# Own rows and records taken by turns in the gram stage of a graph network

## The chip, the cores and the metric

The kernel runs on one core of a Trainium2 chip. The metric is the device time of one execution in microseconds (us); lower is better. Three runs of the kernel before gave 4874.37, 4877.97 and 4884.68 us, with a median of 4877.97 us. A separate profiled execution took 4880.16 us, of which its trace covers a span of 4878.4 us.

## The reference

The reference runs two graph layers over 50,000 nodes with 256 features each and 25,000 edges. `N` is the number of nodes.

```python
def _gcn_conv(h, W, b, src, dst, norm):
    h = h @ W
    msg = h[src] * norm[:, None]
    out = jax.ops.segment_sum(msg, dst, num_segments=N)
    return out + b

h = _bn(_gcn_conv(x, W1, b1, src, dst, norm), g1, be1)   # three of these, batch norm over nodes
h = _bn(_gcn_conv(h, W2, b2, src, dst, norm), g2, be2)
h = _bn(_gcn_conv(h, W3, b3, src, dst, norm), g3, be3)
x = _layernorm(x + h, axis=-1)
# second layer: three sparse hops, spmm(v) = segment_sum(edge_val[:, None] * v[edge_col], edge_row)
X = jnp.stack([x] + hops, axis=2)
out = _layernorm(x + jnp.einsum('nik,iok->no', X, weight), axis=-1)
```

The batch norms need the mean and the variance of every feature over all nodes. The kernel gets them from gram matrices, that is from sums over nodes of x times x transposed.

## The kernel before

The kernel is a chain of blocks. Each block ends with a barrier of all engines, so nothing of the next block starts before the last engine of this one is done. In order they are: loading, counting the degrees, a rank block (it sorts the edges by source), the gram stage (`node_gram_block`), three passes over the edges (`a_pass`), a second sort of the edges, norms, dense, and three hops. The change lies in the gram stage alone.

The gram stage walks over all nodes in 98 groups (`GROUPS`) of 512 rows. Four buffers (`B`) hold a group each. For every group SyncE (SP) issues a load of 128x1112 f32 from `in_xw` into `g_xr` (L679) and, two groups later, a store of the same buffer into the row table `l0_rows` (L668; the trace shows this table as `l_rows`). In between VectorE writes eight columns per row (L725), ScalarE makes a masked copy `g_xm` (L713, four a group), and TensorE adds the products to two PSUM tiles (L759). Before it issues the load of group g, SP waits until TensorE has used the buffer and until the store of group g-4 has landed (L678 is the second wait).

Two more jobs run in this stage beside the groups, because GpSimd (POOL) has nothing else to do in it:

- Own rows. For each of the 196 tiles of 128 edges, the rows of x at the edges' targets are collected into `own_rows`, which the first edge pass reads in order. The rank block has done 70 of the tiles (`OWN_RANK`); the gram stage does the other 126. POOL gathers a tile with an indirect DMA into one of seven buffers of `g_xo` (`R7`, L700), and SP stores it with `keep_own` (L672). POOL waits, before gather u, for the landing of store u-7 (`own_put`). SP waits, before store u, for the landing of gather u (`own_got`).
- Records. POOL scatters the sorted edge records with indirect DMAs into `sorted_rows` (L152), 128 records of four f32 each time. Of 196 such scatters the gram stage does 130 (`REC_GRAM`) and the second edge pass does 66. They wait for nothing within the stage. At its end POOL waits until all of them have landed (`records.end`).

SP is a queue with one order. What stands there behind a waiting `keep_own` (the next group's load, then a store) is issued only after it. Before the change, SP issues up to two `keep_own` a group, from group 3 on, and POOL issues first all 126 gathers and then the 130 record scatters.

The block after the gram stage starts on VectorE with a memset at L902.

Of the kernel before, what the change touches and what calls it, by code (L numbers as in the profile page):

```python
# [24 lines left out]
R7 = 7  # L25
ET = 196
NSLOT = ET * P
EI = ET // RING
GROUPS = 98
# [6 lines left out]
OWN_RANK = 70  # L36
REC_GRAM = 130
# [4 lines left out]
def build_program(nc, d):  # L42

    with ExitStack() as ctx:
        def sb(name, shape, dt=F32):
            return ctx.enter_context(nc.sbuf_tensor(name, shape, dt))
# [3 lines left out]
        def sem(name):  # L50
            in_use.append(nc.alloc_semaphore(name=name))
            return in_use[-1]
# [7 lines left out]
        def sems(name, n=RING):  # L60
            return [sem(f"{name}{k}") for k in range(n)]
# [27 lines left out]
        dstJ = sb("dstJ", [P, ET], I32)  # L89
# [68 lines left out]
        def run_beside(pool, guest, a=0, b=ET):  # L158

            guest.begin(pool)  # L160
            for u in range(a, b):
                guest.pool(pool, u)

        def edge_scatter(name):
            return Scatter(name, srows, NSLOT, rec, place)
# [476 lines left out]
        def node_gram_block():  # L642
            B = 4
            with ExitStack() as c2:
                def tmp(x, shape, dt=F32):
                    return c2.enter_context(nc.sbuf_tensor(f"g_{x}", shape, dt))
                xr, xm = tmp("xr", [P, B, 4, XH]), tmp("xm", [P, 2, 4, F])
                zero, tfull = tmp("zero", [P, XW]), tmp("tfull", [P, NT, 2])
                xo = tmp("xo", [P, R7, F])
                ti, t0, t1 = tmp("ti", [P, NT], I32), tmp("t0", [P, NT]), tmp("t1", [P, NT])  # L650
                pg = [c2.enter_context(nc.psum_tensor(f"g_p{k}", [P, XW], F32)) for k in range(2)]
                masked, cols_in, used, zr, out, tfl, known, chain = [sem(f"g_{x}") for x in ("masked", "cols", "used", "zr", "out", "tfl", "known", "chain")]
                x_in, stored = sems("g_in", B), sems("g_st", B)
                own_got, own_put = sems("g_og", R7), sems("g_op", R7)
                records = edge_scatter("zs")
                own = xown.rearrange("(u p) f -> u p f", p=P)
                xg = d["xw"].rearrange("(s p q) f -> s p (q f)", p=P, q=4)
                hg = hist[0:NPAD, :].rearrange("(s p q) f -> s p (q f)", p=P, q=4)
                free = "p q f -> p (q f)"
                with nc.Block() as block:  # L660
                    @block.sync
                    def _(sp):
                        sp.dma_start(tfull[:].rearrange("p (s q) c -> p s (q c)", q=4),
                                     table.rearrange("(s p q) c -> p s (q c)", p=P, q=4)).then_inc(tfl, 16)

                        def store(g):
                            sp.wait_ge(cols_in, g + 1)
                            sp.dma_start(hg[g], xr[:, g % B].rearrange(free)).then_inc(stored[g % B], 16)  # L668

                        def keep_own(u):  # L670
                            sp.wait_ge(own_got[u % R7], 16 * (u // R7) + 16)
                            sp.dma_start(own[OWN_RANK + u], xo[:, u % R7, :]).then_inc(own_put[u % R7], 16)  # L672

                        kept = 0
                        for g in range(GROUPS):
                            if g >= B:
                                sp.wait_ge(used, g - B + 1)
                                sp.wait_ge(stored[g % B], 16 * (g // B))  # L678
                            sp.dma_start(xr[:, g % B].rearrange(free), xg[g]).then_inc(x_in[g % B], 16)  # L679
                            if g >= 2:  # L680
                                store(g - 2)
                            while kept < ET - OWN_RANK and kept < 2 * g - 4:
                                keep_own(kept)
                                kept += 1
                        store(GROUPS - 2)
                        store(GROUPS - 1)
                        for u in range(kept, ET - OWN_RANK):
                            keep_own(u)
                        for b in range(B):
                            sp.wait_ge(stored[b], 16 * len(range(b, GROUPS, B)))  # L690
                        for r in range(R7):
                            sp.wait_ge(own_put[r], 16 * ((ET - OWN_RANK) // R7))

                    @block.gpsimd
                    def _(pool):
                        node_top = pool.to_reg(NPAD - 1)
                        for u in range(ET - OWN_RANK):
                            if u >= R7:
                                pool.wait_ge(own_put[u % R7], 16 * (u // R7))
                            pool.indirect_dma_start(xo[:, u % R7, :], None, d["x"], bass.IndirectOffsetOnAxis(ap=dstJ[:, OWN_RANK + u:OWN_RANK + u + 1], axis=0),  # L700
                                                    bounds_check=node_top, oob_is_err=False).then_inc(own_got[u % R7], 16)
                        run_beside(pool, records, 0, REC_GRAM)
                        records.end(pool, REC_GRAM)

                    @block.scalar
                    def _(act):
                        act.wait_ge(known, 1)
                        for g in range(GROUPS):
                            act.wait_ge(x_in[g % B], 16 * (g // B) + 16)
                            if g >= 2:  # L710
                                act.wait_ge(used, g - 1)
                            for q in range(4):
                                nc.scalar.activation(xm[:, g % 2, q, :], xr[:, g % B, q, 0:F], ACT.Copy, scale=nonU[:, 4 * g + q:4 * g + q + 1]).then_inc(masked, 1)  # L713

                    @block.vector
                    def _(dve):
                        v = nc.vector
                        link = linker(dve, chain)
                        v.memset(zero[:], 0.0).then_inc(zr, 1)
                        dve.wait_ge(tfl, 16)  # L720
                        v.tensor_scalar(nonU[:], tfull[:, :, 0], float(NPAD), None, ALU.is_lt).then_inc(known, 1)
                        dve.wait_ge(known, 1)
                        for g in range(GROUPS):
                            dve.wait_ge(x_in[g % B], 16 * (g // B) + 16)
                            v.tensor_copy(xr[:, g % B, :, SC:XH], tfull[:, 4 * g:4 * g + 4, :]).then_inc(cols_in, 1)  # L725

                        link(v.tensor_reduce(quad[:], nonU[:], AX.X, ALU.add))
                        link(v.tensor_copy(ti[:], sbase[:]))
                        link(v.tensor_scalar(ti[:], ti[:], 127, None, ALU.bitwise_and))
                        link(v.tensor_copy(t0[:], ti[:]))  # L730
                        link(v.tensor_tensor(t1[:], t0[:], sbase[:], ALU.subtract))
                        link(v.scalar_tensor_tensor(t0[:], t0[:], float(NPAD + P * (ET - 1)), t1[:], ALU.add, ALU.add))
                        link(v.tensor_scalar(t1[:], scnt[:], 0.0, None, ALU.is_gt))
                        link(v.tensor_tensor(zslot[:], t0[:], t1[:], ALU.mult))
                        dve.wait_ge(used, GROUPS + 1)
                        for k in range(2):
                            v.tensor_copy(gram[:, k, P * k:XW], pg[k][:, P * k:XW]).then_inc(out, 1)

                    @block.tensor
                    def _(pe):  # L740
                        pe.wait_ge(zr, 1)
                        open_gram(pe, pg, zero)
                        for g in range(GROUPS):
                            pe.wait_ge(masked, 4 * (g + 1))
                            for q in range(4):
                                last = pair_gram(pe, pg, xm[:, g % 2, q, :], xr[:, g % B, q, 0:XW])
                            last.then_inc(used, 1)
                        close_gram(pe, pg, zero).then_inc(used, 1)
# [1267 lines left out]
```

## Time and profile before

| | us |
|---|---|
| median of three runs | 4877.97 |
| profiled execution | 4880.16 |
| span of its trace | 4878.4 |
| PE busy | 3764.3 (77%) |
| DVE busy | 2395.4 (49%) |
| ACT busy | 1909.0 (39%) |
| POOL busy | 2387.8 (49%) |

The shares are averages over a dozen blocks with different limits. The gram stage is a tenth of the span: its first DMA is issued at 518.6 us and the next block's first instruction starts at 962.64 us. One slice of the page's second part is 122 us long, so the stage fills slices 5 to 8 and 0.3 of the slices on either side.

The profile's chain of work that ended last covers only the last kernel stages, the hops, and none of this stage. For this stage one therefore reads the windows, the waits and the order of time.

### The profile page before, as it was taken

Reading aid. Unit: us, or ns where it says so; the run is one execution under the profiler, and the core shown is the slowest. Engines: PE = TensorE matmul, PEld = TensorE weight load, DVE = VectorE, ACT = ScalarE, POOL = GpSimd, SP = SyncE. Lnnn points to the kernel's source line nnn. Section 1 sums busy time; section 2 is a strip of 40 time slices with the busy share of each in tenths; the row PEclk is TensorE's granted clock in tenths of the full one; section 3 lists DMA queues with packets and bytes.
Section 4 is the critical chain, followed back from the end, with each engine's and each line's share of the span. In section 5 each row is a group of like instructions: output and inputs, shape, how many; then the busy total and the mean of one; then the engine's idle time right before and its main releaser. Section 6 shows DMA issues by size and latency. Waiting matters only on the chain. (4 is left out here: it accounts for less than half of the span.)

```text
span 4878.4 us, 77306 instructions
## 1 busy us (share of the span) xinstructions
PE 3764.3 (77%) x17758; PEld 2893.8 (59%) x17758; DVE 2395.4 (49%) x11027; ACT 1909.0 (39%) x5298; POOL 2387.8 (49%) x2373
## 2 busy tenths in 40 slices
PE   3877677487677756664269999888799699999998
PEld 2233466366455645553147777666577588888887
DVE  4988200055433444444347777666577544444343
ACT  0055344233233312220016666666577533333332
POOL 0775446765477567773000000354455456666664
PEclk9799999799899978776569999999899899999999
DMA  3035899588677845553228888799788633333332
GB/s 119 12 45 162 301 401 367 175 255 251 178 211 214 239 128 150 146 136 93 93 86 279 281 282 286 243 270 267 208 256 254 189 110 115 113 115 114 115 115 86
DMA packets 634513, 910.26 MB, mean 187 GB/s; under 512 B 117777, under 2 KB 508480, under 8 KB 634170
## 3 DMA queue, kind: packets, MB, share of 16 engines
q1 hardware_dynamic: 526762, 683.53, 44.1%
q0 software_dynamic: 107424, 223.06, 17.1%
q8 instruction: 121, 1.98, 0.2%
q14 instruction: 206, 1.69, 0.1%
HBM read 602.91 MB, written 349.88 MB: 195 GB/s over the span
## 5 line engine op out<-in xcount | busy, mean ns | idle before, releaser
L1756 PE MATMUL h_pz<-l1w,h_xT 128*128 128x256 f32 x3136 | 723.7, 384 | 1.5 <-issue 1.5
L1061 PE MATMUL a_ps<-a_xs,a_mw 128*128 128x257 f32 x1176 | 454.8, 474 | 342.2 <-DVE a_mw L922 179.6
L1619 POOL DMA_INDIRECT h_xs<-z_rows,other x196 | 195.2, 996 | 1013.3 <-DVE h_xs L1826 833.7
L1756 PEld LDWEIGHTS h_pz<-l1w,h_xT 128*128 128x128 f32 x3136 | 580.1, 190 | 86.3 <-issue 1.9
L759 PEld LDWEIGHTS a_pg<-a_ty 128*128 128x128 f32 x2352 | 500.7, 214 | 101.4 <-ACT a_ty L894 5.1
L759 PE MATMUL a_pg<-a_ty 128*128 128x260 f32 (+1 forms) x2352 | 548.1, 360 | 3.8 <-ACT a_ty L894 3.8
L1619 POOL DMA_INDIRECT h_xs<-hop,idxh x392 | 396.7, 1012 | 215.6 <-PE h_ps L1775 137.4
L825 POOL DMA_INDIRECT a_xs<-l_rows,idx x392 | 398.4, 1016 | 155.7 <-issue 102.4
L1061 PEld LDWEIGHTS a_ps<-a_xs,a_mw 128*128 128x128 f32 x1176 | 202.8, 216 | 430.2 <-DVE a_mw L922 233.4
L1332 PE MATMUL z_pz<-hmap,z_xT 128*128 128x256 f32 x1568 | 421.4, 392 | 22.8 <-ACT z_xT L1382 22.2
L894 ACT ACTIVATE a_ty<-a_ty,dinv2rep 128x257 f32<-128x257 f32 x392 | 199.4, 509 | 546.7 <-DVE a_ty L935 281.9
L1541 PE MATMUL n_pz<-l1w,n_zT 128*128 128x256 f32 x1568 | 405.9, 382 | 0.0
L1775 PE MATMUL h_ps<-h_xs,h_mw 128*128 128x256 f32 x1176 | 355.3, 384 | 54.3 <-DMA h_xs<-hop,idxh 41.1
L935 DVE TENSOR_TENSOR a_ty<-a_ps,a_xd 128x257 f32<-128x257 f32 x392 | 167.4, 427 | 446.9 <-PE a_ps L1061 422.8
L759 PE MATMUL g_p<-g_xr,g_xm 128*128 128x260 f32 (+1 forms) x1568 | 291.0, 340 | 108.0 <-ACT g_xm L713 108.0
L1463 DVE TENSOR_TENSOR o_ln_t<-h_pz,h_zi 128x256 f32<-128x256 f32 x196 | 83.3, 425 | 557.4 <-PE h_pz L1756 557.4
L1707 ACT ACTIVATE h_xT<-h_pT 128x512 f32<-128x512 f32 x196 | 117.0, 597 | 600.7 <-PE h_pT L1766 600.7
L759 PEld LDWEIGHTS g_p<-g_xr,g_xm 128*128 128x128 f32 x1568 | 248.9, 193 | 150.2 <-ACT g_xm L713 125.2
L1624 POOL DMA_INDIRECT h_zi<-z_rows,dstJ x196 | 196.4, 1002 | 238.6 <-DVE o_ln_t L1463 237.4
L1332 PEld LDWEIGHTS z_pz<-hmap,z_xT 128*128 128x128 f32 x1568 | 269.5, 192 | 60.7 <-ACT z_xT L1382 35.4
L1541 PEld LDWEIGHTS n_pz<-l1w,n_zT 128*128 128x128 f32 x1568 | 269.5, 192 | 20.6
L152 POOL DMA_INDIRECT node_table<-tabv,sidx x196 | 198.2, 1011 | 169.0 <-POOLq L58 104.8
(445 smaller groups left out, 7816.3 us busy)
## 6 DMA issues: line engine op xcount, KB each, us to landing
g_xr<-in_xw SPq DMA_DIRECT2D x98, 556.0 KB
l_rows<-g_xr SPq DMA_DIRECT2D x98, 556.0 KB
l_rows<-a_ty SPq DMA_DIRECT2D x392, 139.0 KB
z_hin<-l_rows SPq DMA_DIRECT2D x98, 556.0 KB
z_rows<-z_o SPq DMA_DIRECT2D x98, 520.0 KB
a_xd<-l_rows SPq DMA_DIRECT2D x392, 128.5 KB
z_xin<-in_x SPq DMA_DIRECT2D x98, 512.0 KB
n_zin<-z_rows SPq DMA_DIRECT2D x392, 128.0 KB
```

The lines of the kernel that those rows point to most:

```text
L152: pool.indirect_dma_start(self.dest, bass.IndirectOffsetOnAxis(ap=self.index[:, u:u + 1], axis=0), self.values[:, u, :], None, bounds_chec ...
L759: last = pe.matmul(pg[k][:, P * k:XW], t[:, P * k:P * k + P], y[:, P * k:XW], start=False, stop=False)
L825: pool.indirect_dma_start(xs[:, r, :], None, table_of, bass.IndirectOffsetOnAxis(ap=idx[:, u:u + 1], axis=0), bounds_check=top, oob_is_err ...
L894: nc.scalar.activation(ty[:, r, 1, 0:W1], ty[:, r, 0, 0:W1], ACT.Copy, scale=scale[:, u:u + 1]).then_inc(yt_ready, 1)
L935: v.tensor_tensor(ty[:, r, 0, 0:W1], ps[u % RING][:, 0:W1], xd[:, r, 0:W1], ALU.add).then_inc(t_ready, 1)
L1061: pe.matmul(ps[u % RING][:, 0:W1], mw[:, u % RING, :], xs[:, r, 0:W1], start=True, stop=True).then_inc(ps_ready, 1)
L1332: pe.matmul(pz[n][:], xT[:, n, c, :], hmap[c][:], start=(c == 0), stop=False)
L1541: last = pe.matmul(self.pz[r % 2][:], self.zT[:, r, c, :], kept_w[0][:, c, :], start=(c == 0), stop=(c == 1))
L1619: pool.indirect_dma_start(xs[:, r, :], None, table_of, bass.IndirectOffsetOnAxis(ap=idx[:, u:u + 1], axis=0), bounds_check=top, oob_is_err ...
L1624: pool.indirect_dma_start(zi[:, u % RING, :], None, zrow, bass.IndirectOffsetOnAxis(ap=dstJ[:, u:u + 1], axis=0), bounds_check=node_top, o ...
L1756: last = pe.matmul(pz[u % 2][:], xT[:, r, c, :], kept_w[c // 2][:, c % 2, :], start=(c == 0), stop=(c == 7))
L1775: pe.matmul(ps[r][:], mw[:, r, :], xs[:, u % R7, 0:F], start=True, stop=True).then_inc(ps_ready, 1)
```

## The change

Two things change, both in `node_gram_block`.

On POOL, the two loops become one: for each of 130 turns it issues the gather of an own tile, while there are any, and then a record scatter. The waits of the gathers stay as they are. All numbers (126 gathers, 130 scatters, seven buffers) stay the same.

On SP, the rule for how many own rows have been stored by group g changes from 2g - 4 to 126 g / 98 - 6. The stores so run from group 5 to the last group, 9 in every 7 groups. At group 97 the count is 119, and the seven that are left are stored behind the last group's store.

```diff
@@ node_gram_block, SP
-                            while kept < ET - OWN_RANK and kept < 2 * g - 4:
+                            while kept < ET - OWN_RANK and kept * GROUPS < (ET - OWN_RANK) * g - 6 * GROUPS:
                                 keep_own(kept)
                                 kept += 1
@@ node_gram_block, POOL
                         node_top = pool.to_reg(NPAD - 1)
-                        for u in range(ET - OWN_RANK):
-                            if u >= R7:
-                                pool.wait_ge(own_put[u % R7], 16 * (u // R7))
-                            pool.indirect_dma_start(xo[:, u % R7, :], None, d["x"], bass.IndirectOffsetOnAxis(ap=dstJ[:, OWN_RANK + u:OWN_RANK + u + 1], axis=0),
-                                                    bounds_check=node_top, oob_is_err=False).then_inc(own_got[u % R7], 16)
-                        run_beside(pool, records, 0, REC_GRAM)
+                        records.begin(pool)
+                        for u in range(REC_GRAM):
+                            if u < ET - OWN_RANK:
+                                if u >= R7:
+                                    pool.wait_ge(own_put[u % R7], 16 * (u // R7))
+                                pool.indirect_dma_start(xo[:, u % R7, :], None, d["x"], bass.IndirectOffsetOnAxis(ap=dstJ[:, OWN_RANK + u:OWN_RANK + u + 1], axis=0),
+                                                        bounds_check=node_top, oob_is_err=False).then_inc(own_got[u % R7], 16)
+                            records.pool(pool, u)
                         records.end(pool, REC_GRAM)
```

The order on SP at the start of the stage, before (`g_xr` is a group's buffer, `l_rows` the row table, `g_xo` an own tile; "x2" is two in a row):

```order
L679 DMA g_xr<-in_xw 128x1112 x3
L668 DMA l_rows<-g_xr 128x1112
L679 DMA g_xr<-in_xw 128x1112
L668 DMA l_rows<-g_xr 128x1112
L672 DMA own_rows<-g_xo 128x256 x2
L679 DMA g_xr<-in_xw 128x1112
L668 DMA l_rows<-g_xr 128x1112
L672 DMA own_rows<-g_xo 128x256 x2
```

And the last groups on SP in the changed kernel, up to the end of the block:

```order
L672 DMA own_rows<-g_xo 128x256 x2
L679 DMA g_xr<-in_xw 128x1112
L668 DMA l_rows<-g_xr 128x1112
L672 DMA own_rows<-g_xo 128x256
L679 DMA g_xr<-in_xw 128x1112
L668 DMA l_rows<-g_xr 128x1112
L672 DMA own_rows<-g_xo 128x256
L668 DMA l_rows<-g_xr 128x1112 x2
L672 DMA own_rows<-g_xo 128x256 x7
L660 UNCONDITIONAL_BRANCH
```

Where there were two own stores a group up to group 65 and none behind it, there is now one or two in each group to the last, and seven behind the last store of a group.

On POOL the end of the stage before, where all the record scatters follow the last gather (`ss_op3` and its like are the names that the buffers' semaphores have from an earlier block):

```order
L700 DMA g_xo<-in_x,dstJ 128x256 [waits ss_op1]
L700 DMA g_xo<-in_x,dstJ 128x256 [waits ss_op2]
L700 DMA g_xo<-in_x,dstJ 128x256 [waits ss_op3]
L152 DMA sorted_rows<-rec,place 25088x4 x130
L660 UNCONDITIONAL_BRANCH [waits ss_op4]
```

The same place in the changed kernel (L702 is the gather of own rows there):

```order
L702 DMA g_xo<-in_x,dstJ 128x256 [waits ss_op1]
L152 DMA sorted_rows<-rec,place 25088x4
L702 DMA g_xo<-in_x,dstJ 128x256 [waits ss_op2]
L152 DMA sorted_rows<-rec,place 25088x4
L702 DMA g_xo<-in_x,dstJ 128x256 [waits ss_op3]
L152 DMA sorted_rows<-rec,place 25088x4 x5
L660 UNCONDITIONAL_BRANCH [waits ss_op4]
```

One scatter now stands between every two gathers, and five are left behind the last gather, where there were 130.

## Rows read from the trace of the kernel before

**Rows 1.** The page's second part: POOL, DMA share and GB/s by slices of 122 us.
```profile
POOL 0775446765477567773000000354455456666664
DMA  3035899588677845553228888799788633333332
GB/s 119 12 45 162 301 401 367 175 255 251 178 211 214 239 128 150 146 136 93 93 86 279 281 282 286 243 270 267 208 256 254 189 110 115 113 115 114 115 115 86
```

**Rows 2.** Order of time: start us, us, engine, line, operation, idle before it.
```profile
519.34 1.00 POOL L700 DMA_INDIRECT g_xo<-in_x,dstJ  x1 [14.28 <-POOLq L58]
...
531.49 0.17 DVE L725 COPY g_xr<-g_tfull 128x8 f32<-128x8 f32 x1 [1.95 <-DMA g_xr<-in_xw]
...
788.12 1.00 POOL L700 DMA_INDIRECT g_xo<-in_x,dstJ  x1 [1.83 <-DMA own_rows<-g_xo]
...
798.33 0.17 DVE L725 COPY g_xr<-g_tfull 128x8 f32<-128x8 f32 x1 [3.44 <-DMA g_xr<-in_xw]
...
909.99 0.33 SPq L679 DMA_DIRECT2D g_xr<-in_xw  x1
...
915.05 0.17 DVE L725 COPY g_xr<-g_tfull 128x8 f32<-128x8 f32 x1 [3.64 <-DMA g_xr<-in_xw]
...
920.49 0.63 DVE L737 COPY gram<-g_p 128x260 f32<-128x260 f32 x2 [1.41 <-PE g_p L764]
...
957.91 0.98 POOL L152 DMA_INDIRECT sorted_rows<-rec,place  x1 [0.30 <-issue]
962.64 0.28 DVE L902 MEMSET a_zero<- 128x260 f32 x1 [41.52 <-PEq L58]
```

**Rows 3.** Waits of POOL, 560 to 780 us.
```profile
POOL g_xo L700 <- DMA own_rows<-g_xo: 96.4, 53, 3.1
POOL g_xo L700 <- issue: 19.4, 54, 3.3
```

**Rows 4.** Waits of SP's queue, 560 to 780 us: total us, times, longest.
```profile
SPq L672 <- DMA g_xo<-in_x,dstJ: 75.4, 53, 2.4
SPq L678 <- DMA l_rows<-g_xr: 48.5, 48, 1.9
```

**Rows 5.** Windows: stretch, its us, busy time of each engine, granted clock, DMA share, GB/s.
```profile
560.00:780.00 220.00, 156.08 (x849) 133.00 (x848) 11.82 (x53) 90.29 (x212) 105.84 (x107) 0.99 1.03 402
800.00:910.00 110.00, 87.43 (x480) 74.62 (x480) 5.84 (x30) 51.06 (x121) 83.94 (x86) 1.00 0.97 316
925.00:955.00 30.00, 0.00 (x0) 0.00 (x0) 0.00 (x0) 0.00 (x0) 20.95 (x22) 0.50 0.02 1
...
535.00:555.00 20.00, 17.11 (x86) 15.08 (x86) 0.69 (x4) 7.73 (x19) 5.98 (x6) 0.85 0.92 311
```

**Rows 6.** Waits of SP's queue, 800 to 910 us.
```profile
SPq L678 <- DMA l_rows<-g_xr: 78.8, 30, 3.8
SPq L679 <- PE g_p L759: 0.7, 2, 0.4
```

**Rows 7.** Windows of the copies of L725 alone: DVE busy (count), clock, DMA share, GB/s.
```profile
560.00:780.00 220.00, 11.82 (x53) 0.99 1.03 402
798.00:915.00 117.00, 6.18 (x32) 1.00 0.97 315
```

**Rows 8.** DMA issues of 519 to 790 us, with KB (of 1024 bytes) each.
```profile
g_xr<-in_xw SPq DMA_DIRECT2D x65, 556.0 KB
l_rows<-g_xr SPq DMA_DIRECT2D x63, 556.0 KB
own_rows<-g_xo SPq DMA_DIRECT2D x123, 128.0 KB
```

**Rows 9.** Order of time on POOL in the second edge pass.
```profile
1450.25 1.00 POOL L825 DMA_INDIRECT a_xs<-l_rows,idx  x1 [0.30 <-issue]
1451.55 1.02 POOL L152 DMA_INDIRECT sorted_rows<-rec,place  x1 [0.30 <-issue]
1452.88 1.03 POOL L825 DMA_INDIRECT a_xs<-l_rows,idx  x1 [0.30 <-issue]
```

## The prediction

> **What bounds the stage now.** I read the page's slices first. The reader is to see that the stage begins with the busiest DMA stretch of the kernel (301 and 401 GB/s), that it thins out (367), and that the next slice falls to 175 while POOL goes on [rows 1]. The chain of waits says nothing here, since it covers only the hops, so I went on to the order of time. There the stage has a tail. The last group's load lands at 915.05 us, the gram matrix is copied out by 921.1 us (920.49 + 0.63), and then every engine but POOL stands still. POOL issues its last record scatter at 957.91, and the next block's first instruction starts at 962.64 [rows 2]. So POOL ends the stage, 41.5 us behind everything else. It ends it because it had nothing but gathers until 788.12 [rows 2], and 130 scatters at 0.98 us each, with 0.30 us ahead of each, take 166 us from there [rows 2].
>
> Next I asked why POOL took until 788 us for 126 gathers. It was held back: in 220 us it waited 96.4 us for stores of own rows to land [rows 3], and SP for its part waited 75.4 us for gathers [rows 4]. In the same stretch the DMA share is 1.03 and 402 GB/s move [rows 5]. So up to 790 us the stage is bound by the DMA engines. From 800 to 910 us there are no own rows, only groups and records. The DMA share is 0.97, but only 316 GB/s move [rows 5], and SP waits 78.8 of 110 us for a group's store to land [rows 6]. This part is not at the rate that the engines can do.
>
> The period of a group is read from the copies of L725, one a group. In the first part 53 in 220 us are 4.15 us a group, with two own tiles. In the second the copies of the last 33 groups lie between 798.33 and 915.05: 32 periods of 3.65 us, with no own tile [rows 2, 5, 7]. As a check on the first: a group moves 2 x 556 KB = 1.139 MB, and an own tile 2 x 128 KB = 0.262 MB (gathered and stored) [rows 8]. 1.139 + 2 x 0.262 = 1.663 MB in 4.15 us is 401 GB/s, the rate that the window has.
>
> **The change, part by part.** No instruction of work is added or taken away. 126 gathers, 126 own stores, 130 scatters and 196 transfers of groups stay. Two things move.
>
> *POOL's tail.* The scatters move beside the groups. POOL's whole issue time is 256 instructions x 1.33 us (a gather and a scatter by turns in the second edge pass start 1.30 and 1.33 us apart [rows 9]) = 340 us, which from 519.3 would end at 860, ahead of the last group. From there on POOL is paced by SP's own stores. Per group it needs 1.286 x 2.66 = 3.42 us, less than any period below, so it keeps up, with a ring of seven buffers as slack. What is left behind the last group is this. Let L be the landing of the last load. Own store 118 stands behind the load and the store that SP issues at L - 5.1 (915.05 - 909.99 [rows 2]), so it is issued at about L - 3.8. It lands some 5 us later, as a load takes 5.1, so at about L + 1.5. That frees the last gather. Five scatters follow it, and the last begins 1.3 x 5 = 6.5 us later, at L + 8. From the last scatter's start to the next block it took 962.64 - 957.91 = 4.7 us [rows 2]. That is L + 13. The other candidates are earlier: the gram copy ends at L + 6, as now. The last own stores are 7 x 128 KB, 2.3 us of DMA at 402 GB/s, behind a gather that lands near L + 5, so they are through by about L + 10. The tail from L to the next block is 47.6 us before (962.64 - 915.05) and 13 now, from 10 (gram copy and barrier alone) to 20 (if the last gather is freed one group and a half later). **Saved: 34.6 us, if L stays.**
>
> *The groups.* L now depends on the period with 1.286 own tiles and 1.33 scatters a group. Bounds:
> - At the full rate of the first part, 1.139 + 1.286 x 0.262 = 1.476 MB at 402 GB/s is 3.67 us. Records by themselves cost a DMA share of 0.02 over 30 us for 22 scatters, 0.03 us each [rows 5], so 0.04 a group. 3.71 us, which is also just above the 3.65 that a group takes without own tiles.
> - On a straight line between the two periods of the trace (3.65 with none, 4.15 with two) it is 3.97 us.
> - If the whole gap of the second part (3.65 less 1.139 MB at 402 GB/s, 2.83, is 0.82 us for 2.8 scatters a group, 0.29 us each) were the scatters' doing, it is 3.67 + 1.33 x 0.29 = 4.05 us.
>
> I take 3.83, between the first two. For the lower one speaks that the gap was there without a single scatter as well: from 535 to 555 us, with POOL's gathers just starting and no record under way, 311 GB/s moved [rows 5]. A slack queue is then what costs, and own tiles fill it. For the upper speaks that SP's wait for the store of four groups ago stays. The start loses about 4 us against the steady rate ((402 - 311)/402 x 20 us), and I keep that. L = 531.5 + 97 x 3.83 + 4 = 907. Before it was 915. **Saved: 8 us** (from 20 at 3.71 to -11 at 4.05).
>
> The Trainium skill (DMA: Bandwidth & Descriptors, Specifications) gives about 358 GB/s as the HBM limit of a core. By that rule the 144.6 MB of the stage would take 404 us however they are spread, and L could not come before 923 us. That is the outcome of rival 1, below, by another way. The trace does not agree, with 402 GB/s over 220 us [rows 5], so the rule adds nothing to that rival's chance. The same section says that transfers below 512 bytes make the DMA engine read, modify and write; a record is 16 bytes. It would stand behind the third bound; the stretch of scatters alone, at a share of 0.02 [rows 5], shows little of it.
>
> *Sum.* 34.6 + 8 = 42.6 us. The next block begins at 920 where it was at 962.64, and nothing in it depends on the order in which its inputs were written, so the rest moves up as it is. 4880.16 - 42.6 = 4837.6 us for the profiled execution. It stood 2.2 us above the median of the runs (4877.97), so against the median **4836 us** (4835.4, rounded).
>
> **Rivals.**
> 1. *The groups get no faster, or slower.* Own tiles and scatters beside each other cost as on the straight line or as in the third bound. L is then 920 (3.97, with the 4 us) to 928 (4.05). The stage ends at 933 to 941 and the time is 4848 to 4857. For it: the 316 GB/s stretch is exactly the one with scatters. Against it: 535 to 555 us. If the period even stays at the 4.15 of the first part, L = 938 and the next block begins at 951, 4866 us.
> 2. *The queue is full all the way.* 3.71 us, no loss at the start, a tail of 10: L = 891, next block at 901, 4816 us. For it: share 1.03 over 220 us. Against it: fewer own tiles keep the queue less full than two did.
> 3. *The tail doesn't go.* If POOL falls behind (each of its waits for a store now also delays the scatter behind it), the scatters pile up behind the last group as before. 96.4 us of waits in 220 speak for it. Against it, these waits came from SP's pace of two a group. To give the whole gain back POOL would have to take 3.4 us a pair instead of 2.66 ((957.9 - 519.3 - 5.3)/126 = 3.44). That is no change, 4870 to 4886 us.
> 4. *Slower: SP stands behind gathers.* SP issues an own store only after its gather has landed, and the next group's load and store stand behind it. A gather is now issued behind a scatter, up to 1.3 us later. SP waited 75.4/53 = 1.42 us per wait already [rows 4]. If each of 1.286 own stores a group waited as long on top of the 3.65 us of a group, the period would be 5.5 us, L would be 1069, the next block would begin at 1082, and the kernel would be about 119 us slower, near 4997 us. It decides from 0.56 us per own store (a period of 4.37, at which the next block begins 10 us later than now). Against it: seven buffers at 1.286 a group turn over in 5.4 groups, some 20 us, where at two a group it was 3.5 groups, 14.5 us. A gather has 6 us more to land.
>
> **How the numbers follow.** Forecast, 4824 to 4846 us: 0.50. Rival 1: 0.33, of which 0.05 above 4858. Rival 2, below 4824: 0.10. Rival 3: 0.03. Rival 4: 0.04. The range of 4816 to 4858 takes in the tail's 10 to 20 us and the periods from 3.71 to 4.05, and leaves out about 0.15. The forecast's own range is 4824 to 4846. What a measurement can tell from no change is 0.2%, 10 us. Faster by more than that is 0.50 + 0.33 + 0.10 less 0.01, so 0.92; within it 0.04; slower 0.04.
>
> **What would show it.** In the changed kernel's trace the last scatter should begin within about 10 us of the last copy of L725, and the next block's memset about 13 us behind that copy. Copies of L725 over the middle of the stage should be 3.7 to 3.95 us apart, and GB/s in the page's slices even, at 375 to 400 rather than 401, 367, 175. SP's waits for gathers should nearly vanish. The forecast is wrong if the period is above 3.95 (rival 1), if POOL still issues scatters one behind another after 920 us (rival 3), or if SP's largest wait is for gathers (rival 4).

## The result and the profile after

The changed kernel was timed twice against the one before, each time in six of its runs. The first time it took 4862.15 us (median, 4859.60 to 4867.49) against 4877.77 us, a ratio of 0.9967 with a 95% interval of 0.9954 to 0.9979. The second time it took 4845.94 us against 4872.00 us, a ratio of 0.9945 (0.9930 to 0.9960). It is faster, by 16 and by 26 us. The forecast was 42 us, 4836 us, with a range of 4816 to 4858, and the first result lies 4 us above it.

The page of the changed kernel, first line and three lines of the slices:

```profile
span 4861.0 us, 77306 instructions
...
POOL 0775566665477477772000000355455456666664
...
DMA  4035899888688655543238888899788633333332
GB/s 123 10 45 161 289 364 368 279 252 251 173 213 216 201 151 150 146 134 97 72 112 281 280 282 284 242 269 272 204 252 246 188 113 114 114 115 114 115 115 85
```

Slices 6 to 8 answer to 401, 367, 175 of [rows 1]. The traffic is even now, as the change says, but it is even at 364 and 368 GB/s, where the forecast wanted 375 to 400. The slice behind the stage is fuller, 279 against 175, because the idle tail is gone from it.

The end of the stage, in order of time (start us, us, engine, line):

```profile
907.61 0.59 SPq L668 DMA_DIRECT2D l_rows<-g_xr  x1
...
917.69 0.24 DVE L727 COPY g_xr<-g_tfull 128x8 f32<-128x8 f32 x1 [3.61 <-DMA g_xr<-in_xw]
...
918.33 6.87 SPq L672 DMA_DIRECT2D own_rows<-g_xo  x7
...
919.58 1.02 POOL L702 DMA_INDIRECT g_xo<-in_x,dstJ  x1 [0.32 <-DMA own_rows<-g_xo]
...
923.13 0.63 DVE L739 COPY gram<-g_p 128x260 f32<-128x260 f32 x2 [1.36 <-PE g_p L766]
...
926.23 0.98 POOL L152 DMA_INDIRECT sorted_rows<-rec,place  x1 [0.30 <-issue]
934.06 0.28 DVE L904 MEMSET a_zero<- 128x260 f32 x1 [10.30 <-PEq L58]
```

This answers to [rows 2]. The reader is to see two things. POOL's last scatter now begins 8.5 us behind the last load's landing (926.23 - 917.69), where it was 42.9 us behind, so the tail went as forecast. But that landing is at 917.69, later than the 915.05 of before, where the forecast had it at 907.

The groups over the steady part, and all that SP waited for in it (windows of L727: us, DVE busy and count, clock, DMA share, GB/s; then waits: total us, times, longest):

```profile
560.00:900.00 340.00, 17.16 (x84) 0.98 1.02 365
```

```profile
SPq L678 <- DMA l_rows<-g_xr: 177.7, 74, 3.4
```

84 copies in 340 us are 4.05 us a group, and from the first landing (530.0) to the last it is 3.997. The waits are those of 560 to 860 us. SP no longer waits for gathers at all, where it waited 75.4 us in [rows 4]. It now waits for one thing, the landing of the store of four groups ago, as in [rows 6].

### The profile page after: what moved, and what is told of

The parts are those of the page before. It is cut to its first block and busy times, and to the rows that moved or that the text cites. A ratio compares the mean times of both kernels' runs of the same rounds, so it can differ in the third digit from the quotient of the medians.

```text
span 4861.0 us, 77306 instructions
## 1 busy us (share of the span) xinstructions
PE 3766.6 (77%) x17758; PEld 2896.3 (60%) x17758; DVE 2391.0 (49%) x11027; ACT 1908.1 (39%) x5298; POOL 2392.9 (49%) x2373
```

## The experiments

In these, "period" is the time from the first group's landing to the last one's, over 97. The kernel before has (915.05 - 531.49)/97 = 3.954, in two parts of 4.15 and 3.65. Two theories were put up. Theory A: four buffers can't keep the DMA queue full, so that a group takes about 3.65 us even with nothing beside it, and each own tile adds about 0.25 us. Theory B: a scatter beside the stream takes 0.29 us from it. In the cuts of code, a line of three dots stands for lines left out.

**Scatters beside the groups alone, then groups alone (e1_records_first).**

```diff
-while kept < ET - OWN_RANK and kept < 2 * g - 4:
+while kept < ET - OWN_RANK and kept < 0:
...
+run_beside(pool, records, 0, REC_GRAM)
+pool.wait_ge(used, GROUPS + 1)
 for u in range(ET - OWN_RANK):        # the gathers
...
-run_beside(pool, records, 0, REC_GRAM)
```

> All 130 record scatters go first (done some 167 us into the gram stage), and own rows are gathered and stored only after the last group, so the stage has two stretches: groups with 2.8 scatters each, then groups with nothing beside them. The kernel is some 100 us longer for the own rows at the end. Theory A (a stream of groups with nothing to fill its queue has a period of about 3.65 us by itself, and own rows add about 0.25 us each; scatters cost nothing): both stretches have a period of 3.6 to 3.7 us. Theory B (a scatter takes 0.29 us from the stream beside it): 3.65 us with scatters, 2.8 to 2.95 us without.

Windows with every engine (PE, PEld, DVE, ACT, POOL busy and count; clock, DMA share, GB/s), first with scatters and then without:

```profile
560.00:680.00 120.00, 93.40 (x515) 80.09 (x516) 6.86 (x32) 55.58 (x131) 86.76 (x89) 1.00 0.98 308
700.00:860.00 160.00, 130.28 (x716) 112.08 (x715) 7.59 (x44) 74.98 (x176) 0.00 (x0) 0.99 0.96 317
```

The period over all is 3.61 us. The two stretches differ by 3% in GB/s, 3.70 us a group (1.139 MB at 308 GB/s) against 3.59, with POOL's column at 89 scatters and at none. Theory A holds for the stream with no own rows, and theory B is out: the 316 GB/s of [rows 5] were not the scatters' doing. The 0.11 us between the two stretches, for 2.7 scatters a group, is 0.04 us each. Beside groups alone a scatter so costs little more than the 0.03 us of the forecast. The run took 4958.5 us, with the own rows behind the groups.

**Six group buffers in the kernel before (e9_before_six).** One line, `B = 6` for `B = 4`.

> The kernel before with six group buffers and nothing else changed: all gathers first at two a group, then all scatters. Theory A (depth only helps where POOL's tail doesn't set the end): the groups without own rows go down from 3.65 to about 2.95 us, the last load lands near 890, but POOL's 130 scatters start at 785 to 790 as before and end at 955, so the next block starts within 5 us of where it was and the kernel gains nothing (within 10 us of before). If depth helps by itself, 20 us or more.

```profile
560.00:780.00 220.00, 155.74 (x846) 132.82 (x847) 10.74 (x53) 89.38 (x211) 105.56 (x106) 0.99 1.03 399
800.00:870.00 70.00, 67.92 (x378) 58.43 (x377) 4.45 (x24) 39.77 (x94) 53.48 (x55) 1.00 1.02 387
```

```profile
952.96 0.28 DVE L902 MEMSET a_zero<- 128x260 f32 x1 [62.37 <-PEq L58]
```

With two own tiles a group nothing changes (399 GB/s against 402). In the stretch without own tiles, scatters beside it as before, 387 GB/s move instead of 316, a period of 2.94 us (1.139 MB at that rate) instead of 3.65. So the buffers were the bound of that stretch. And the kernel gains nothing from it, 4857.53 against 4861.30 us, ratio 0.999 (0.998 to 1.000). The groups are done earlier (last landing 884.5), and VectorE then sits idle for 62.37 us instead of 41.52 [rows 2], as POOL's tail still sets the end.

**SP's half of the change alone, twice (e2_sp_alone, e12_sp_alone_again).**

```diff
-while kept < ET - OWN_RANK and kept < 2 * g - 4:
+while kept < ET - OWN_RANK and kept * GROUPS < (ET - OWN_RANK) * g - 6 * GROUPS:
```

> Only SP's half of the change: own rows stored evenly, POOL gathers first and scatters after. Theory A: period 3.95 to 4.0 us, as in the changed kernel (4.00). Theory B: no scatter is beside the groups until POOL has its last gather, so 3.67 to 3.75 us, the last load landing near 895. In both, all 130 scatters are left to the end of the stage (166 us from about L), so the kernel is 110 to 130 us slower than before.

> SP's half alone a second time, for its period, on which the cost of a scatter beside the stream rests (4.00 with scatters in two profiles, 3.84 without in one). If the difference is real: 3.80 to 3.88 again. If it was chance: 3.95 or more.

The windows of L725 in the first run, and in the second:

```profile
560.00:890.00 330.00, 15.38 (x84) 0.98 1.02 380
```

```profile
560.00:890.00 330.00, 14.70 (x83) 0.99 1.02 376
```

The period is 3.84 and 3.88 us, between what the two theories gave; neither is right alone. So own rows evenly, with nothing else beside, come out near what the forecast took for the whole (3.83, and 3.87 with its 4 us at the start). The changed kernel has 4.00 in both of its profiles. Putting the scatters between the gathers therefore costs 0.12 to 0.16 us a group, 0.09 to 0.12 us a scatter. This is the price of the turns as a whole: a gather is then also issued later. The kernel took 4993.81 us, ratio 1.0263 (1.0246 to 1.0280), since the scatters follow the last group. The second time, in one run of each, it took 5017.99 us against 4881.53. Spreading the stores without interleaving POOL makes the kernel slower.

**POOL's half alone (e3_pool_alone).** The changed kernel with `kept < 2 * g - 4` put back.

> Only POOL's half of the change: gathers and scatters by turns, SP stores two own rows a group from group 3. POOL's pair takes 2.66 us, so it can feed 1.5 own rows a group of 4 us, and SP asks for two: SP will wait for gathers. Theory A: 126 own rows at 2.66 us each are done near 860 us, in that stretch the period is twice 2.66, 5.3 us (64 groups), then 3.65: last load at about 519+340+34x3.65 = 983, slower than before by 30 to 40 us. Theory B the same start, then 2.85 us a group, last load near 955. If POOL's pace is not what binds, the last load lands near 915 as in both kernels and the tail is gone: a gain of 25 to 30 us.

```profile
600.00:800.00 200.00, 135.53 (x608) 114.47 (x608) 7.88 (x38) 63.97 (x151) 153.86 (x152) 0.86 0.95 316
```

```profile
SPq L672 <- DMA g_xo<-in_x,dstJ: 120.9, 70, 4.8
SPq L668 <- DVE g_xr L727: 2.2, 6, 0.5
```

Both are of 600 to 800 us. 38 groups in 200 us are 5.3 us each, which is two pairs of POOL's. SP stands 120.9 of 200 us behind gathers, and with it the next group's load. The last load lands at 971.2, where before it was 915.05. The kernel is a little slower: 4884.43 against 4869.03 us, ratio 1.0037 (1.0025 to 1.0050). It is the mechanism of the prediction's slower rival, and it is there when SP asks for two own rows a group, more than POOL can feed by turns. The tail between the last landing and the next block is only 7 us here, as everything else is long done.

**Six and eight buffers in the changed kernel (e4_six_buffers, e8_eight_buffers).** `B = 6` and `B = 8` for `B = 4`.

> The changed kernel with six group buffers instead of four: the load of group g waits for the store of group g-6. Theory A (the queue of transfers runs dry on some engines because only four groups may be under way): period down from 4.00 to about 3.7, the kernel 25 us or more faster than the changed one. Theory B (scatters beside the stream lengthen its transfers): period stays at 3.9 to 4.0, gain under 8 us.

> The changed kernel with eight group buffers. If six already keep the queue full: period 3.68 to 3.74, within 5 us of six buffers. If depth still counts: 3.6 or less.

Six buffers, windows of L727 and SP's waits, both of 560 to 860 us:

```profile
560.00:860.00 300.00, 15.10 (x80) 1.00 1.03 394
```

```profile
SPq L668 <- DVE g_xr L727: 147.4, 80, 3.1
SPq L679 <- PE g_p L761: 0.9, 4, 0.3
```

The wait for the old store (L678) is gone. SP waits at L668 for the landing of the group that it is to store. The period is 3.72 us with six buffers and 3.70 with eight, and the rate 394 and 395 GB/s. The times are 4822.37 us, ratio 0.9911 (0.9894 to 0.9927), and 4816.09 us, ratio 0.9885 (0.9865 to 0.9905). The two intervals overlap and the periods differ by 0.5%, so six are as good as eight. Against the changed kernel it is 17 to 28 us more (0.9911 is 43 us off 4869, less the 26 or 16).

**Scatters left out of the full queue (e6_sp_alone_six).** SP's half alone, with `B = 6`.

> Own rows evenly, no scatter beside the groups (they follow, as in the run of SP's half alone), but six group buffers. Asks whether a scatter beside the stream costs when the queue is deep. If it costs the DMA engines' own time, 0.03 us each: period 3.67 to 3.70 against 3.72 of six buffers with scatters. If it costs 0.12 us each whatever the depth: 3.55 to 3.60, which is below the 3.67 that 402 GB/s allow.

```profile
560.00:860.00 300.00, 14.16 (x81) 0.99 1.03 404
```

The period is (880.2 - 530.4)/97 = 3.61 us, against 3.72 with the scatters. That is 0.11 us a group, 0.08 a scatter, in a queue that is full, from one profile of either kernel. It lies at the edge of the second expectation and clear of the first, which took the 0.03 us of the stretch in which scatters ran alone [rows 5]. As in e2, the price is that of the turns as a whole. With the scatters behind the groups the run took 4966.53 us.

**A memset in the place of the scatter (e7_memset_turns).**

```diff
+nc.gpsimd.memset(scratch[:], 0.0).then_inc(filled, 1)     # 128x1024, in each turn
+pool.wait_ge(filled, u + 1)
-records.pool(pool, u)                                     # now behind all turns
```

> Four buffers, own rows evenly; POOL's turn is a gather and a memset of its own scratch tile of about 1 us in the place of the scatter, and the 130 scatters follow at the end (the kernel is some 120 us longer for it). The period was 3.84 with no scatter and 4.00 with them. Theory T (it is the transfers of the scatter that lengthen the period): about 3.84. Theory P (it is that the gathers come later, at POOL's pace of turns): about 4.00.

```profile
L732 DVE COPY g_xr<-g_tfull x98: 171/738/1747, 535.1 to 917.3; 128x8 f32<-128x8 f32 x98
```

```profile
707.47 1.00 POOL L704 DMA_INDIRECT g_xo<-in_x,dstJ  x1 [0.27 <-POOL g_scratch L706]
708.47 0.96 POOL L706 MEMSET g_scratch<- 128x1024 f32 x1
```

From 535.1 to 917.3 it is 3.94 us a group, between the two theories. The second number of the first row is the median of VectorE's copy, 738 ns instead of 173. That did not hold up SP, whose only wait from 560 to 860 us is for the landing of old stores:

```profile
SPq L680 <- DMA l_rows<-g_xr: 165.4, 76, 3.4
```

So turns with no transfer of a scatter in them lengthened the period too, by 0.06 to 0.10 us (3.94 against 3.88 and 3.84), and the transfers would be left with the rest, about 0.06 (4.00 less 3.94). This is one profile, and two profiles of one kernel differ by up to 0.04, so that both have a part is likely and the shares are not settled. The run took 5004.61 us, with the scatters behind the groups.

**The changed kernel again (e5_changed_again).**

> The changed kernel a second time, for its time against the one before and for a second profile. In the first pair of profiles the gram stage was 27 us shorter but the kernel only 17 us; the blocks behind the stage took 11 us longer. Theory A (the other blocks scatter by some 10 us between executions, whatever the gram stage does): the time from the next block to the end is nearer to the 3900 to 3916 us of the other profiles, and the gain over 5 rounds lies between 15 and 28 us. Theory B (the change costs 10 us later on): again 11 us or more above the kernel before's, gain 12 to 18 us.

The page's span and the next block's first instruction:

```profile
span 4849.0 us, 77306 instructions
```

```profile
932.71 0.28 DVE L904 MEMSET a_zero<- 128x260 f32 x1 [11.32 <-PEq L58]
```

The stage repeats: period 4.00 us both times, next block at 934.06 and 932.71. What does not repeat is the rest. From the next block to the end it took 3915.8 us in the kernel before (4878.4 - 962.64), 3926.9 in the first profile of the changed one and 3916.3 in the second. Theory A of that expectation holds: the second profile of the same kernel is without the 11 us. The other versions that leave these blocks alone spread as far, from 3897.2 (e3, 4875.5 - 978.34) to 3925.9 (e12, 5016.2 - 1090.32). Of the timings, the first gain falls within theory B's 12 to 18 us, and the second within theory A's 15 to 28.

**A version that beats both (e10_spread_150, e11_spread_164).** Six buffers; more of the scatters in this stage instead of in the second edge pass; the gathers spread between them so that no scatter is left over; SP's last own store with the last group.

```diff
-REC_GRAM = 130
+REC_GRAM = 150                         # or 164
-            B = 4
+            B = 6
-while kept < ET - OWN_RANK and kept * GROUPS < (ET - OWN_RANK) * g - 6 * GROUPS:
+while kept < ET - OWN_RANK and kept * GROUPS < (ET - OWN_RANK + R7) * g - 6 * GROUPS:
-for u in range(REC_GRAM):
-    if u < ET - OWN_RANK:
+u = 0
+for v in range(REC_GRAM):
+    while u < ET - OWN_RANK and u * REC_GRAM <= v * (ET - OWN_RANK):
...
+        u += 1
-    records.pool(pool, u)
+    records.pool(pool, v)
```

> Six buffers; 150 scatters in the gram stage instead of 130, spread evenly between the 126 gathers so that none is left behind the last one; SP's own stores end with the last group (a slope of 133/98 instead of 126/98). The second edge pass has 20 scatters fewer, and is bound by POOL while it has them: two tiles take 3.95 us with one and 2.9 without, 1.05 us saved a scatter, 21 us. Cost in the gram stage: 20 x 0.1 = 2 us; tail 17 down to 11. Expected 25 us less than six buffers, a ratio near 0.986 to the kernel before. If POOL becomes the bound of the gram stage (276 x 1.33 = 367 us, ending near 886 without any wait) the gain is under 10 us.

> The same with 164 scatters: 36 us saved in the second edge pass, and POOL has 290 instructions, 386 us, ending near 905 without any wait, so it binds the gram stage and L is some 10 us later than with 150. Net 0 to 5 us better than with 150; worse by 10 if SP's waits for gathers add up.

With 150, the end of the stage and the block behind the second edge pass:

```profile
894.26 0.17 DVE L729 COPY g_xr<-g_tfull 128x8 f32<-128x8 f32 x1 [3.12 <-DMA g_xr<-in_xw]
...
901.38 0.28 DVE L906 MEMSET a_zero<- 128x260 f32 x1 [1.04 <-PEq L58]
1266.12 0.28 DVE L906 MEMSET a_zero<- 128x260 f32 x1 [7.80 <-PEq L58]
1652.47 0.28 DVE L906 MEMSET a_zero<- 128x260 f32 x1 [9.04 <-PEq L58]
```

The tail from the last landing to the next block is 7.1 us, where the changed kernel has 16.4. The period is 3.80 us (landings from 525.6 to 894.3), 0.08 longer than with 130 scatters. POOL has become the pace here already: its last scatter begins at 885.3, as the expectation reckoned for a POOL that waits for nothing (886). The gain was not under 10 us, as was expected for that case. SP waits for gathers:

```profile
SPq L672 <- DMA g_xo<-in_x,dstJ: 91.7, 65, 3.8
```

That is of 560 to 860 us, as the row below for 164. With six buffers and 130 scatters SP waited for no gather there. The second edge pass takes 386.4 us (1652.47 - 1266.12). With six buffers and 130 scatters it was 398.2, so 20 scatters saved 11.8 us there, 0.6 each, where 1.05 was expected. The time is 4796.66 us, ratio 0.9868 (0.9852 to 0.9885), 26 us under six buffers by the two medians, or 21 us by the ratios (0.9911 less 0.9868 of 4861). With 164 it is 4795.19 us, ratio 0.9869 (0.9853 to 0.9886), the same. The second edge pass is 16 us shorter again (370.3 us, 1650.15 - 1279.86), but the block behind the gram stage begins 17.9 us later (919.27). SP's waits there show why:

```profile
SPq L672 <- DMA g_xo<-in_x,dstJ: 141.1, 82, 4.1
```

In 300 us (560 to 860) SP waits 141.1 us for gathers, so POOL is the bound of the gram stage, at a period of 3.97 us.

## Why the prediction was wrong

The direction, the cause of the gain and its place were right. The size was not: 16 us in the timing it was measured by, 26 in the other. On the first pair of profiles the account is complete. The forecast took 42.6 us off, and the span fell by 17.4 (4878.4 to 4861.0). The missing 25.2 us are 10.7 in the groups (last landing 917.7 instead of 907), 3.4 in the tail (16.4 instead of 13) and 11.1 in the blocks behind the stage.

For the tail, these are SP's waits of 905 to 935 us in the changed kernel, and the window of 928 to 934 us (L660 is the barrier at the block's end, L672 the own stores):

```profile
SPq L660 <- PEq L660: 6.4, 1, 6.4
SPq L672 <- DMA g_xo<-in_x,dstJ: 3.1, 1, 3.1
```

```profile
928.00:934.00 6.00, 0.00 (x0) 0.00 (x0) 0.00 (x0) 0.00 (x0) 0.00 (x0) 0.50 0.00 0
```

1. *POOL's tail.* Its events came as forecast. The last gather began at L + 1.9 (forecast L + 1.5) and the last scatter at L + 8.5 (forecast L + 8). The seven last own stores, of whose 6.87 us on SP 3.1 are a wait for the last gather, had landed at L + 8.9 (926.6), inside the forecast's L + 10. After that SP stood at the barrier for 6.4 us, and from 928 us on no DMA was busy. The term that failed is the 4.7 us from the last scatter's start to the next block. It was read from a kernel that ends in 130 scatters, and it measured 7.8 (934.06 - 926.23). The trace's instruction records tell what grew. Behind its last wait POOL executes a DRAIN, an instruction that closes the block and that no view counts as busy. It took 4.55 us (from 928.54), where it took 1.44 before (from 960.22). Its 4.55 us stand in the second profile and with six and eight buffers as well. In e10 POOL is through with its last scatter 8 us ahead of the last landing, so its DRAIN (6.34 us, from 891.6) is over before the gram matrix is copied out, and the tail is 7.1 us.
2. *The groups.* This step failed by the most. The 3.83 us with 4 us at the start are 3.87 over all 97 groups. That is the period without scatters (3.84 and 3.88 in e2 and e12); with them it was 4.00. Scatters had been priced at 0.03 us each, from a stretch in which they ran alone. Put between the gathers they cost 0.09 to 0.12 us each with four buffers and 0.08 with six. The 97 periods took 387.7 us (530.0 to 917.7) and not 375.5, which is 12.2 us more, and the first group landed 1.5 us earlier than before, which leaves the 10.7 us of L. The argument from 535 to 555 us was right in what it said, that a slack queue is slow with no scatter in sight (e1), and wrong in what it left out, that the turns cost as well. There was luck too. In the steady part the period was 4.05 us, 0.22 above the 3.83, which is 21 us over 97 periods. Some 0.08 of the 0.22 was there without scatters, as 1.476 MB at the 380 and 376 GB/s of e2 and e12 are 3.88 and 3.93 us. Nine of the 21 us came back, because the stage did not lose the 4 us at its start and its first and last groups were 5 us quicker than the steady pace.
3. *The third bound*, 0.29 us a scatter, was worked out by giving the whole gap of the second part to the scatters. e1 and e9 show that it was the four buffers. So the 4.05 us held as an upper bound for a wrong reason. (At 4.05 the groups would have lost 13 us by the forecast's own sum, 928 less 915, and not 11.) The straight line between the two periods of the trace (3.97) came nearest to the 4.00 measured. Of the rivals the first came true on the stage, the groups no faster: the next block at 933 was its lower end.
4. *The rest moves up as it is.* A single profile doesn't show this to better than some 11 us (e5), so a forecast that goes by one profile of a stage can't be held to less than that. From the first landing to the next block the two profiles of the changed kernel are 27.1 and 25.6 us shorter than the one before (404.1 and 405.6 instead of 431.2). The second timing, 26 us, agrees with that. The first, 16 us, is less, and what kept it low is not known.
5. *POOL keeps up* (rival 3) and *SP doesn't stand behind gathers* (rival 4) both held at 1.286 own rows a group, and e3 shows how near rival 4 is: at two a group it makes the kernel slower. The period and the wait that rival 4 reckoned with are what e3 has: 5.3 us (reckoned 5.5) and 120.9/76 = 1.59 us for each own store (two for each of the 38 groups; reckoned 1.42). The kernel lost 15 us and not 119, because at two a group the own rows are over at 855 us instead of lasting to the end, and the tail is gone.
6. *The 358 GB/s of the Trainium skill* (DMA: Bandwidth & Descriptors, Specifications). The last landing of 923 us by that rule is near the 917.7 measured, but not by that mechanism: with six buffers the same bytes moved at 394 GB/s, and without scatters at 404.

Still open is how the 0.08 to 0.12 us of a turn divide between the scatter's transfers and the later gathers. e7 has a part of it without any transfer of a scatter, and e1 has only 0.04 us a scatter where no gathers run. Open as well is what POOL's DRAIN waits for.

## What to carry to other kernels

When one engine's leftover work sets the end of a block, mixing it into the block removes the tail, but the work then takes its price from the stream beside it. That price can't be read where the work ran alone: a scatter cost 0.03 us alone, 0.04 beside the groups, and 0.08 to 0.12 by turns with the gathers. How long a block takes to close can change too: from the last scatter's start it was 4.7 us before and 7.8 after. Before spreading transfers to fill a gap in the DMA rate, ask what the stream waits for in the gap: here it was the landing of a store four buffers back, which two more buffers took away (period 3.65 to 2.94 us), and which spreading filled only in part. The two edits pay more together than apart: the buffers gave nothing clear of noise without the interleaving (4 us), the interleaving 16 to 26 us without the buffers, and both together 43 (by the ratio) to 47 us (by the medians).

## What the runs showed of the hardware

- A stream of loads and stores of 556 KB each over four buffers moved 308 to 317 GB/s while the profile's DMA share stood at 0.96 to 0.98 (e1). Over six buffers it moved 387 (e9). A share near 1 is no sign that the rate can't rise; GB/s beside it tells.
- A memset of 128x1024 f32 on GpSimd (0.96 us) raised the median of VectorE's copies of 128x8 from 173 to 738 ns (e7). With the indirect DMA issues of GpSimd that stood in its place the median is 172 ns.
- GpSimd's DRAIN at the end of the block took 1.44 us in the runs that end in 130 scatters (before, e2, e6, e7, e9, e12), 4.55 us in those with five scatters behind the last gather (changed kernel twice, e4, e8), and 6.34 and 7.65 us in those with one (e10, e11). No DMA was busy during the 4.55 us of the changed kernel.
- The same program's blocks behind the stage took 3926.9 and 3916.3 us in two profiles.
